# Graph layers on one core: the dense stage in two parts around the map's scatter, masked column sums, and 46 instead of 36 early gathers

**Profiler page.** How to read it: one execution, slowest core, us unless ns; L and a number is a source line. 1 busy time by engine, 2 the same in 40 slices (tenths; PEclk the granted TensorE clock), 3 DMA queues, 4 the chain that set the end, 5 groups by cost and what they waited for, 6 DMA issues and landing times.

```text
span 7141.1 us, 82492 instructions
## 1 busy us (share of the span) xinstructions
PE 5786.0 (81%) x14069; PEld 2394.4 (34%) x14069; DVE 5194.7 (73%) x7922; ACT 3591.8 (50%) x6256; POOL 4766.3 (67%) x3741
## 2 busy tenths in 40 slices
PE   4898889879968988888888875676667798885887
PEld 2444444434422222222222222333333343332333
DVE  3666666657769999999999965777778644474786
ACT  2888888856622222222222222333434477674786
POOL 5888888888877555555444108888888488268887
PEclk9999999989977777777777766777877799997999
DMA  2777777786522111111111104444444499754553
GB/s 66 187 186 187 183 188 187 175 139 118 116 61 37 35 37 36 34 34 34 34 34 34 27 10 102 116 118 118 119 116 119 109 215 215 173 124 106 112 116 76
DMA packets 971366, 755.65 MB, mean 106 GB/s; under 512 B 681089, under 2 KB 880267, under 8 KB 971144
## 3 DMA queue, kind: packets, MB, share of 16 engines
q1 hardware_dynamic: 783944, 598.95, 35.0%
q0 software_dynamic: 187200, 154.72, 11.5%
HBM read 405.02 MB, written 348.00 MB: 105 GB/s over the span
## 4 chain that ended last, share of the span: by engine, by line
PE 27%; DVE 18%; POOL 16%; SPq 16%; issue 15%; ACT 5%; DMA 2%; DVEq 1%; ACTq 0%; POOLq 0%
PE PA L821 17%; SPq L464 9%; PE PB L821 9%; POOL BIG L681 7%; POOL TILE L681 7%; DVE BIG L1318 5%; ACT SQ L1059 3%; SPq L449 3%; DVE XD L1318 3%; SPq L452 2%; POOL out L784 1%; DMA UN<-MB 1%; DVE WD L1344 1%; POOL BIG L697 1%; DVE Y L1344 1%
## 5 line engine op out<-in xcount | busy, mean ns | idle before, releaser
L681 POOL DMA_INDIRECT TILE<-T,MAPV x800 | 1074.9, 1344 | 1186.6 <-issue 1175.9
L1059 ACT ACTIVATE SQ<-SQ 128x500 f32<-128x500 f32 (+2 forms) x1800 | 1094.7, 616 | 185.1 <-DVE H L1544 94.0
L1059 ACT ACTIVATE SQ<-PA,VEC 128x500 f32<-128x500 f32 x950 | 637.8, 671 | 709.6 <-PE PA L821 585.2
L821 PE MATMUL PA<-SQ,AVG 128*128 128x500 f32 x1200 | 695.7, 669 | 50.2 <-ACT SQ L1059 48.0
L697 POOL DMA_INDIRECT BIG<-T,MAPV x400 | 494.7, 1237 | 305.1 <-issue 200.9
L784 POOL DMA_INDIRECT out<-ROWS,SCATI x400 | 538.5, 1346 | 194.9 <-issue 169.9
L697 POOL DMA_INDIRECT BIG<-x,DSTI x400 | 501.8, 1254 | 188.4 <-issue 121.3
L697 POOL DMA_INDIRECT MAPV<-MAP,SRCI x400 | 539.0, 1348 | 123.9 <-issue 121.6
L681 POOL DMA_INDIRECT BIG<-TU,DSTI x400 | 528.5, 1321 | 121.9 <-issue 121.9
L728 POOL DMA_INDIRECT MAP<-MAPV,SCATI x400 | 509.5, 1274 | 122.0 <-issue 115.9
L697 POOL DMA_INDIRECT BIG<-x,SRCI x400 | 502.0, 1255 | 122.0 <-issue 122.0
(11 more groups left out here) (278 smaller groups left out, 12123.0 us busy)
## 6 DMA issues: line engine op xcount, KB each, us to landing
T<-ROWS SPq DMA_DIRECT2D x150, 448.0 KB
MA<-MASKS SPq DMA_DIRECT2D x400, 125.0 KB
T<-ROWS SPq DMA_DIRECT2D x300, 112.0 KB
XD<-xT SPq DMA_DIRECT2D x200, 125.0 KB
XG<-BIG POOLq DMA_DIRECT2D x50, 500.0 KB
XN<-H SPq DMA_DIRECT2D x200, 125.0 KB
UN<-MB SPq DMA_DIRECT2D x200, 125.0 KB
MB<-MASKS SPq DMA_DIRECT2D x200, 125.0 KB
```

Source lines behind the costliest of these rows:

```text
L681: g.indirect_dma_start(tile[l][0:TE, c:c + cols], None, table, bass.IndirectOffsetOnAxis(index(q * J2 + h * J + j), 0)).then_inc(P.got[l], 16)
L821: return t.matmul(o, a, b, start=start, stop=stop)
L1059: a.activation(o(l), in_(l), f, **kw).then_inc(P.s[l], 1)
```

**Timings so far.**

| what | before |
|---|---|
| time, median of 3 | 7144.18 us (7141.27 to 7150.14) |
| profiled execution: its own time, span in the profile | 7143.21 us, 7141.1 us |
| PE busy, granted clock over the span | 5786.0 us (81%), 0.84 |
| DVE / ACT / POOL busy | 5194.7 (73%) / 3591.8 (50%) / 4766.3 us (67%) |
| DMA: bytes, mean rate | 755.65 MB, 106 GB/s |
| dense stage / P0 and rest of the map / P1 / P2 / P4 / P3, roughly | to 1510 / 2050 / 4270 / 5570 / 6240 / 7142 us |

**Computes.**

```python
edge_index = jnp.stack([src, dst])
x = _layernorm(x + L0(x, edge_index))                  # relu messages, segment sum, relu update, layer norm
x = _layernorm(x + L1(x, edge_index, edge_attr_16))    # 4-head attention with self loops, elu, layer norm
x = _layernorm(x + L2(x, edge_index, edge_attr_16))    # 8-head attention, gate, then over all nodes:
                                                       #   mean = out.mean(axis=0); var = out.var(axis=0)
                                                       #   out = (out - mean) * rsqrt(var + 1e-5) * gamma + beta
x = _layernorm(x + L3(x, edge_attr_64, src, dst))      # filtered messages, segment sum, softplus
```

**Modification.**

- The dense stage is cut in two. The first part (`dense0`, phase PL) ends with x1: rows to T1, columns to a new tensor X1. The second (`dense`, phase PD) loads x1 from X1 and does the rest. The products are the same ones.
- GpSimd does the map's scatter first, then the feature gathers of P0. Between the two dense parts the map and a copy of its first state (MAP0) are loaded and compared; the result, 1 for an untouched node, is stored in UNTOUCHED. The second dense part loads it as a mask for each block and sums u times mask, and its square. VectorE does the masked sum together with the product; ScalarE sums the squares.
- TU, its stores, P2's 400 gathers from it, the transpose, the masking and the two sums of what was gathered, and P2's load of one mask are gone.
- 46 instead of 36 of the last stage's 50 pairs of gathers are issued ahead. The pair buffers' semaphores are shared between P0 and P3.
- The tables that order the instructions of the lanes (`PACE`) are set anew for the two dense parts and for P2.

The core of the diff (in `gpsimd`, the loop over `pair_gather` and `pair_store` stands behind the map's scatter instead of ahead of it):

```diff
-AHEAD3 = 36
+AHEAD3 = 46
...
-        TU = nc.dram_tensor("TU", (N, D), F32).ap()
+        X1 = nc.dram_tensor("X1", (D, N), F32).ap()
+        MAP0 = nc.dram_tensor("MAP0", (N, 2), I32).ap()
+        UNTOUCHED = nc.dram_tensor("UNTOUCHED", (N,), F32).ap()
...
-        PD = Phase("d1", *nodes, "upd", "updrelu", *ln_names(1), "res1", *ln_names(2), "outT1", "proj", "rows1",
-                   *elu_steps[1:], *ln_names(3), "res3", *ln_names(4), "outT2", "xr", "rows2", "xrb",
-                   *gate_steps, "u", "outT3", "us", "rows3", "uq")
+        PL = Phase("d0", *nodes, "upd", "updrelu", *ln_names(1), "res1", *ln_names(2), "outT", "rows")
+        PD = Phase("d1", *nodes, "proj", *elu_steps[1:], *ln_names(3), "res3", *ln_names(4), "outT2", "xr",
+                   "rows2", "xrb", *gate_steps, "u", "outT3", "um", "us", "rows3")
...
+            first_credit(PL)
+
+            def loadsL(i, l):
+                b = pair(i, l)
+                for half, hs in enumerate(HALF):
+                    load(PL, l, XD[l][hs, :], xT[:, bass.ds(node_at(b, half), W)])
+
+            def storesL(i, l):
+                b = pair(i, l)
+                store_rows_of(PL, l, node_rows(T1, b), row_tile(TILE[l], D))
+                for half, hs in enumerate(HALF):
+                    store(PL, l, X1[:, bass.ds(node_at(b, half), W)], H[l][hs, :])
+
+            run(PL, loadsL, "res1", ("rows", storesL))
+
+
+            sp.wait_ge(map_done, 1)
+            for k in range(len(WD)):
+                sp.dma_start(WD[k][0:MP, 0:W].bitcast(I32), map_v[:, k * W:(k + 1) * W]).then_inc(map_loaded, 16)
+                sp.dma_start(RW[k][0:MP, 0:W].bitcast(I32), map_0[:, k * W:(k + 1) * W]).then_inc(map_loaded, 16)
+            wait_phase_done(sp, PL)
+            sp.wait_ge(untouched_ready, 1)
+            un_v = UNTOUCHED.rearrange("(p n) -> p n", p=MP)
+            for k in range(len(WD)):
+                sp.dma_start(un_v[:, k * (W // 2):(k + 1) * (W // 2)], MX[k][0:MP, 0:W // 2]).then_inc(untouched_out, 16)
+            sp.wait_ge(untouched_out, 16 * len(WD))
             first_credit(PD)
 
             def loadsD(i, l):
                 b = pair(i, l)
                 for half, hs in enumerate(HALF):
-                    load(PD, l, XD[l][hs, :], xT[:, bass.ds(node_at(b, half), W)])
-
-            def stores1(i, l):
-                store_rows_of(PD, l, node_rows(T1, pair(i, l)), row_tile(TILE[l], D))
+                    n = node_at(b, half)
+                    load(PD, l, Y[l][hs, :], X1[:, bass.ds(n, W)])
+
+            def maskD(i, l):
+                for half, hs in enumerate(HALF):
+                    n = node_at(pair(i, l), half)
+                    sp.dma_start(MA[l][hs, :], spread(UNTOUCHED[bass.ds(n, W)].unsqueeze(0), 64)).then_inc(late_mask[l], 16)
+
+            def moreD(i, l):
+                if not isinstance(i, int) or i + 1 < PD.n(l):
+                    maskD(i + 1, l)
 
             def stores3(i, l):
                 b = pair(i, l)
                 store_rows_of(PD, l, node_rows(T3, b), row_tile(ROWS[l], 2 * D))
                 for half, hs in enumerate(HALF):
                     store_rows_of(PD, l, node_rows(T2, b)[:, half], row_tile(ROWS[l], 2 * D)[:, half, :, D:2 * D])
-                    store_rows_of(PD, l, rows_in_order(TU, node_at(b, half)), row_tile(ROWS[l], 2 * D)[:, half, :, 0:D])
                     store(PD, l, XN[:, bass.ds(node_at(b, half), W)], H[l][hs, :])
                     store(PD, l, UN[:, bass.ds(node_at(b, half), W)], MB[l][hs, :])
 
-            run(PD, loadsD, "res1", ("rows1", stores1), ("uq", stores3))
+            for l in range(L):
+                maskD(0, l)
+            run(PD, loadsD, "res3", ("um", moreD), ("rows3", stores3))
...
+            g.sem_inc(map_done, 1)
...
-            gathers(P2, "dT", [(FIRSTC, TILE, D, T2), (DSTC, DTILE, D, TU)])
+            gathers(P2, "tT", [(FIRSTC, TILE, D, T2)])
...
-            def dense(i, l):
-                P = PD
+            def dense0(i, l):
+                P = PL
                 if (yield 0):
                     fresh(P, i, l, 2, 0)
                     mm(PA[l][:, 0:W], w_updx, XD[l][:, :]).then_inc(P.s[l], 1)
                 yield from ln_pe(P, i, l, 1, "updrelu", (Y,))
                 yield from ln_pe(P, i, l, 2, "res1", (Y,))
-                yield from outT(P, i, l, "norm2", Y, PB)
-                yield from pe_next(P, i, l, "outT1", lambda l: mm(PA[l][:, 0:W], g_sum, Y[l][:, :]))
-                yield from ln_pe(P, i, l, 3, "elu_res", (H,))
+                yield from outT(P, i, l, "norm2", H, PB)
+
+            PL.loop(t, dense0)
+
+
+            def dense(i, l):
+                P = PD
+                if (yield 0):
+                    fresh(P, i, l, 2, 0)
+                    mm(PA[l][:, 0:W], g_sum, Y[l][:, :]).then_inc(P.s[l], 1)
+                yield from ln_pe(P, i, l, 3, "elu_res", (XD,))
...
-                yield from both_tiles(P, i, l, 14, 4 * J)
-                yield from pe(P, i, l, "own", lambda l: turn(PA[l], lambda j: DTILE[l][0:TE, j * 128:(j + 1) * 128]))
+                yield from both_tiles(P, i, l, 12, 2 * J)
...
-                yield from sum_of(P, i, l, STATD, 0, MB, "u")
-                yield from sum_of(P, i, l, STATD, 1, MB, "us")
+                yield from sum_of(P, i, l, STATD, 1, WD, "um")
...
-                yield from sum_of(P, i, l, STATF, 0, Y, "dm")
-                yield from sum_of(P, i, l, STATF, 1, Y, "hold0")
...
 
+            def dense0(i, l):
+                P = PL
+                yield from ln_dve(P, i, l, 1, Y, ("g0", XD))
+                if (yield P.place("rstd2")):
+                    d.wait_ge(P.store[l], i * (16 * P.stores) + 16 * P.stores)
+                yield from ln_dve(P, i, l, 2, H, bias="cb0")
+                yield from stage(P, i, l, "outT", lambda l: d.tensor_copy(row_tile(TILE[l], D), turned_rows(PB[l])))
+
+            PL.loop(d, dense0)
+
+            d.wait_ge(map_loaded, 16 * 2 * len(WD))
+            for k in range(len(WD)):
+                now, start = (b[k][0:MP, 0:W].bitcast(I32).rearrange("p (n k) -> p n k", k=2)[:, :, 0] for b in (WD, RW))
+                link(d.tensor_tensor(MX[k][0:MP, 0:W // 2], now, start, ALU.is_equal))
+            d.sem_inc(untouched_ready, 1)
+
             def dense(i, l):
...
+                if (yield P.place("u")):
+                    d.wait_ge(late_mask[l], i * (16 * 2) + 16 * 2)
+                yield from stage(P, i, l, "u", lambda l: d.scalar_tensor_tensor(
+                    out=WD[l][:, :], in0=MB[l][:, :], scalar=1.0, in1=MA[l][:, :], op0=ALU.mult, op1=ALU.mult,
+                    accum_out=STATD[:, 0, bass.ds(pair(i, l), 1)]))
+                yield from stage(P, i, l, "um", lambda l: d.tensor_copy(xu_rows(l, 0), turned_rows(PA[l])))
...
-                    yield from tt(P, i, l, "dT", on(Y), on(PA), lambda l: S[l][2], ALU.mult)
...
-            link(d.tensor_reduce(SUMS[:, 2:4], STATF[:, :, :], AX.X, ALU.add))
-            link(d.tensor_tensor(SUMS[:, 0:2], SUMS[:, 0:2], SUMS[:, 2:4], ALU.subtract))
```

More of the change, by code:

```diff
@@ L163, in program @@
         STATE = sb("STATE", [128, 2, NQ])
-        STATF = sb("STATF", [128, 2, NQ])
         SUMS = sb("SUMS", [128, 4])
@@ L182, in program @@
         MAPBUF = [b[0:MP, 0:W].bitcast(I32) for b in WD]
-        DTILE = [b[:, 512:1024] for b in BIG1]
         XIN1, UIN1 = ([b[:, c:c + W] for b in BIG1] for c in (0, 512))
@@ L197, in program @@
         pairs_in, pairs_out = ([sem(f"{n}{l}") for l in range(L)] for n in ("pairs_in", "pairs_out"))
-        rows_in3, rows_out3 = ([sem(f"{n}{l}") for l in range(L)] for n in ("rows_in", "rows_out"))
+        map_done, map_loaded, untouched_ready = sem("map_done"), sem("map_loaded"), sem("untouched_ready")
+        untouched_out = sem("untouched_out")
         late_mask = [sem(f"late_mask{l}") for l in range(L)]
@@ L272, in program @@
                    *elu_steps[:-1], *ln_names(3), "res3", *ln_names(4), *out_steps)
-        P2 = Phase("l2", *edges, "tT", "cat", "own", "dT", "dm", "ds", "hold0", "dq", "hold1", "q", "qb", "kv", "qk", "vc", "logit", "lg",
+        P2 = Phase("l2", *edges, "tT", "cat", "own", "hold0", "hold1", "q", "qb", "kv", "qk", "vc", "logit", "lg",
                    "mc0", "mx0", "mc1", "mx1", "dr", "drn", "dw", "exp", "den0", "den1", "b", "wv", "s0", "s1",
@@ L280, in program @@
         P4 = Phase("d3", *nodes, "lin", "lrelu", *ln_names(1), *ln_names(2), *out_steps)
-        for P_, n_ in ((P0, 2), (P1, 4), (P2, 2), (PD, 16), (P4, 4)):
+        for P_, n_ in ((PL, 4), (P0, 2), (P1, 4), (P2, 2), (PD, 10), (P4, 4)):
             P_.stores, P_.credit = n_, n_
@@ L403, in _ @@
             sp.wait_ge(built, 3)
-            map_v = MAP.rearrange("(p n) k -> p (n k)", p=MP)
+            map_v, map_0 = (t.rearrange("(p n) k -> p (n k)", p=MP) for t in (MAP, MAP0))
             for k, b in enumerate(MAPBUF):
                 sp.dma_start(map_v[:, k * W:(k + 1) * W], b).then_inc(pdma, 16)
```

(62 more changed lines are left out.)

**Effect.** The kernel now needs 1.5% more time.

| | before | after |
|---|---|---|
| time, median of 3 | 7144.18 us | 7252.7 us (7251.88 to 7257.67) |
| ratio, 95% interval | | 1.0152 (1.0129 to 1.0175) |
| span of the profiled execution | 7141.1 us | 7251.0 us |
| DMA, whole span | 755.65 MB | 783.08 MB |
| PE busy, granted clock over the span | 5786.0 us, 0.84 | 5828.5 us, 0.833 |

A forecast was written before the change was run, and what follows sets the result against it. GpSimd was taken to bound the second edge layer and the last edge layer, TensorE the dense stage; 7144 - 215 - 100 + 75 gave about 6904 us, between 6810 and 6995.

The forecast's parts named there:

- transfers should not decide: the dense stage holds the queues 75% busy: Dense stage: transfers were expected not to set the time, as its queues were 75% busy; no cost was counted.
- Small rows of dense u leave as larger rows of x1 and masks come.: Dense stage transfers: dropped small u rows were set against added larger x1 and mask rows; no cost was counted.
- The fill, the drain and the wait for the map: Between the dense parts: second fill and drain, map scatters to 710 us, some 20 for masks; dense end 75 us later.
- Feature gathers end near 1960 us, and the first edge layer stays just behind them: First edge layer: follows the feature gathers, 1.56 us each, so 75 us is lost, not more.
- The second edge layer: GpSimd's 25.9 us a pair falls to VectorE's 21.7 as 400 gathers go; fifty pairs save about 215 us.
- The last edge layer: GpSimd's 104 us stand is filled by ten more pairs of gathers; TensorE follows closely, so 100 us saved.
- The way to a slower kernel: Split costs 150 us through crowded transfers in second dense part, with two other events: about 7200 us; slower 0.05.
- two events that did not come: Second edge layer held by its lanes' carried scans at 25 us a pair; tail held by TensorE.

**Why the prediction was wrong.**

The main cause: the second dense part is bound by its transfers, not by TensorE. It took 1205 us, 12.0 us a block, where the forecast comes to about 905 by the same marks (from 730 us to 1560 + 75). With its mask and x1 loaded once for each lane and T2 stored in larger packets, all computing kept, it took 914 us, and the kernel 6935.49 instead of 7252.7 us. That kernel leaves out the masks and x1 of all but a lane's first block, and T2's rows of nodes hold x1 instead of x2. Which side of the transfers is short was not separated: their bytes, their packets, or SyncE's time to issue them, 10.2 of 11.9 us a block without one wait. The trace speaks for the last, but no run shows it alone.

- **The step that failed: "transfers should not decide: the dense stage holds the queues 75% busy".** It read a mean share of 75% as a quarter of room, and had no term for SyncE, which issues the transfers one after the other. The share did not show the room: it stayed at 75 to 76%, with 182 to 192 GB/s, in the undivided stage, in the second part, and in the second part without its mask loads, while the first part reached 88% with 147 GB/s. The time of a block followed the bytes: 14.0 us for 2.04 MB of SyncE's transfers before, 11.9 us for 1.80 MB after, and 1.4 us less when 0.256 MB of masks were left out. It followed SyncE's issue time as closely: 12.0, 10.2 and 8.9 us a block. The undivided stage ran close to both limits at once, TensorE 90% busy, and SyncE's issue instructions filling 853 of 1000 us with 16 us of waits.
- **What the split did to that balance.** It took five of twelve products out of the second part, but only the load of the input, T1 and the dense u rows from its transfers, and put the load of x1 and the masks in. Counted in tensors of 25.6 MB, the undivided stage moved eight. The first part moves three, the second seven: X1, the masks, T3 (two), T2, XN and UN. TensorE's need fell to 60% (from 14.0 to about 8.4 us a block by the forecast), the bytes only to 88% and SyncE's issue time to 85%. Meanwhile the first part, with TensorE 98% busy, left nothing that the second could use.
- **"Small rows of dense u leave as larger rows of x1 and masks come."** Right about packets (166954 / 84 = 1990 a block instead of 279796 / 89 = 3140), and wrong in taking it as even: 51 MB of x1 and 26 MB of masks for 26 MB of u. The packets that are left count too: with T2 stored in 750 packets fewer a block and the same bytes, the second part took 1.2 us a block less, but SyncE's issue time fell with them, from 10.2 to 8.8 us.
- **The fill, the drain and the wait for the map** were sized about right: second part foreseen from about 730 us, measured from 718.5. The first part ended near 638 us instead of 660, the map's scatter near 698 instead of 710.
- **"Feature gathers end near 1960 us, and the first edge layer stays just behind them"** held in direction: they ended near 1990, the layer began at 1923.6 and took 462 us as before, so the dense stage's loss of 364 us went through whole. Foreseen were 75.
- **The second edge layer, 215 us foreseen, 167 measured.** The mechanism was right: 400 gathers of dense u gone, GpSimd no longer the limit. VectorE took the lead, but at 214 of 250 us, 86%, not the 91% carried over from the first edge layer, so a pair took 23.0 us instead of 21.7 (41 pairs end between 4810.3 and 5731.9 us); its longest wait there is for TensorE's products, 65 us of 950.
- **The last edge layer, 100 us foreseen, 104 measured,** with GpSimd's 104 us of standing gone and the tail at 218 of 250 us of TensorE as before.
- **The way to a slower kernel was named** ("the split costs 150 us through crowded transfers in the second dense part"), with a twentieth of the chances, too little and together with two events that did not come. The crowding alone was enough: 364 us lost against 271 gained.
- Of two rival readings one fell. With the wait for a lane's stores put six steps later the kernel took 7253.47 us, as without it; the waiting went over to the loads of x1. The other, that SyncE's issuing holds the part, stays open: with four of the fourteen transfers a block issued by ScalarE the part became 64 us shorter, of some 300 missing. VectorE no longer waited for the stores, but ScalarE stood 168 of 800 us in its own issuing and held the others up.

What stays open: which side of the transfers is short. Every run that helped shortened SyncE's issue time, and all but the one with ScalarE the bytes or the packets with it. Against full DMA engines speak the 205 GB/s that the same transfers reached when two engines issued them, and the shares of other stages of this kernel: 0.88 in the first dense part, 0.90 (at 215 GB/s) in the second dense stage near the end. Against issuing alone speaks that SyncE's remaining issues became longer when ScalarE issued beside it. A run that shortens the issuing and keeps bytes, packets and the other engines' work is missing. Single DMA engines were not seen apart, so whether a few of the 16 are full while others wait is not shown.

**What to carry to other kernels.**

Before a stage is cut in two, count for each part its transfers beside its computing: bytes, packets, and the time that the issuing engine spends on them. A stage that holds two resources near their limits hides the second one, and a cut that moves computing out of a part without its transfers lays it bare. A DMA share below one is no proof of room; look for waits on stores, and whether the engine that issues ever waits. When issues are moved to another engine, count what they cost there. When a wait moves with the place where it is put and the time does not, look for what is full behind it.

**What was not expected of the hardware.**

- A mean busy share of the DMA engines did not tell how much room there was: 0.75 with 192 GB/s in the second part, 0.78 with 211 GB/s when its 256 B packets became 1 KB, and 0.88 with only 147 GB/s in the first part.
- Issue instructions are not free: SyncE's fourteen a block took 10.2 of 11.9 us, 860 of 1000 us without a wait. Their length is not fixed: the stores to T2 and T3 took 0.83 us each, 1.06 us when ScalarE put four stores a block on a queue of its own, and 0.60 us when T2's packets of 256 B became 1 KB.
- TensorE's mean granted clock in the dense parts was lower where it waited more: 0.95 in the undivided stage at 90% busy, 0.86 in the second part at 73%, and 0.97 at 87% when there were fewer transfers, between the levels of 1.2 GHz (0.5) and 2.4 GHz (1.0). In the second part it stood up to 7.8 us at a time behind VectorE's H, which waits for the stores. Busy share alone does not give the clock: the first edge layer has 89% at 0.72.
